# Routed experts behind linear attention on one core: result numbers copied out of the row slots, row loads reordered, constants split, first expert loads moved

## The chip, the cores and the metric

One core of a Trainium2 chip runs the whole program; nothing is shared with other cores. The metric is the device time of one execution in microseconds (us), as the median of three runs. Five engines work side by side, each through its own list of instructions, and wait for each other on semaphores: TensorE (PE, matmuls; PEld its weight loads), VectorE (DVE), ScalarE (ACT), GpSimd (POOL) and SyncE (SP), which here only issues transfers between the core's memory (SBUF) and the device's (HBM).

## What is computed

The input x has 16 sequences of 512 tokens with 128 numbers each: 8192 tokens, all in float32. Each token is normalised to xn, and the output is x plus two branches of xn.

```python
q, k, v = silu(xn @ Wq), silu(xn @ Wk), xn @ Wv          # 16 heads of 8
q, k = lrpe(q, theta), lrpe(k, theta)                    # [t*cos, t*sin], 16 features a head
out = (causal_mask * (q @ k.T)) @ v                      # no softmax
attn = layernorm((out @ Wo) * sigmoid(xn @ G1 @ G2)) * gamma + beta

topw, sel = top_k(xn @ Wg, 3)                            # 3 of 12 experts for each token
cw = softmax(topw)
y_e = gelu(xn @ Wup[e] + bup[e]) @ Wdown[e] + bdown[e]   # 128 -> 512 -> 128
return x + attn + sum_over_chosen(cw * y_e)
```

## The kernel before

The program has four stages.

**Normalise and route (0 to about 83 us).** 16 batches of 512 tokens go through VectorE (statistics), GpSimd (reciprocal square root), ScalarE (the scaling), TensorE (transposes and the router's matmul), back over ScalarE to VectorE (the three best experts of each token). VectorE's loop is `group(i)`, with one of 11 steps of `angles(i)` (sines and cosines for q and k) behind each of the first 11 groups; ahead of the first step, at i == 0, it waits for the constant table and for theta (lines 1107 to 1114). One load brings the whole constant table (`cst`, 841.5 KB). GpSimd and TensorE wait for it too before they begin, and TensorE multiplies G1 and G2 first, which ScalarE copies out (lines 567 to 570, 761 and 762). At the end counts and ranks give every (token, expert) pair a place in a buffer sorted by expert.

**Attention (about 83 to 373 us).** 64 chunks of 128 tokens, four to a batch. For a later chunk SyncE stores the values v of a chunk to `kept_v` (`keep_v`) and loads them back into the blocks of a masked layout, `vmask`, with four small transfers (`load_vmask`, which waits until the store has landed). Meanwhile GpSimd scatters the rows (normalised token, number of the result row, weight) to `rows_sorted` in HBM, 192 indirect transfers, which count up `scattered`. VectorE computes which expert each tile belongs to in batch 14 (`tile_experts`, `tiles_ready`).

**Experts (about 377 to 786 us).** The sorted rows are cut into 90 pair tiles (256 rows) and 23 single tiles (128 rows), each of one expert. Round n has five pair tiles and one single (j = 5), and there are 18 rounds (`ROUNDS_C`); a last partial round has five singles. Tile s = 6n + j uses slot j of a ring of six (`RING`) for expert weights (`ring_w`, 578 KB), rows (`ring_x`) and results (`ring_y`). For each tile:

- SyncE loads the expert (`load_expert`, line 380, after `y_biased` of the tile six before has freed the slot) and the rows (`load_rows`, line 398; L404 for pairs, L402 for singles). `load_rows(n, j)` waits on `y_stored[j]`, until the stores of the tile six before have landed, as these read their row numbers from column D of `ring_x`. `stage_c` of SyncE issues the rows of tile s+4 (`ROWS_AHEAD`) and then the expert of tile s+6.
- TensorE, in iteration s, transposes the rows of tile s+2 (`rows_T`, L709), multiplies tile s+1 up (L720) and tile s down (L731).
- ScalarE applies gelu (L879). VectorE copies the transposed rows (`copy_xT`, L1068), adds the bias (`add_bias`, L1206, after a wait on `y_stored[j]` of the tile six before; it counts `y_biased`) and multiplies by the weight (L1211, which counts `y_ready`). In rounds 1 to 16 it also finishes a batch of the attention branch (`finish`), for which SyncE loads x again (`load_res`, L409).
- GpSimd, after `y_ready`, stores the results with one indirect transfer for 128 rows (L544) that takes its row numbers from `ring_x`; each adds 16 to `y_stored[j]` when it has landed. Ahead of the first tile it raises 8192 variances to the power of -1/2 (L535, helper L462).

Ahead of the first round, and behind all of attention in its queue, SyncE issues experts 0 and 1, waits for `scattered`, then rows 0 to 3, then experts 2 to 5 (lines 392 to 416).

**Combine (786 to 837 us).** The results come back in the order of tokens; VectorE adds three for each token, and the output is stored.

Of the kernel before, what the change touches and what calls it, by code (L numbers as in the profile page):

```python
# [31 lines left out]
P = 128  # L32
# [29 lines left out]
PR = 8  # L62
# [7 lines left out]
ROWS_AHEAD = 4  # L70
# [3 lines left out]
assert ROUNDS_C * (RING - 1) == PAIRS and ROWS_AHEAD < LAST < RING  # L74
# [5 lines left out]
for _name, _width in (("ident", P), ("causal", BLOCKS), ("before", P), ("ones", P), ("pos", S), ("pairmask", 2), ("phase", 1), ("blockdiag", 2 * P), ("slot", SLOT_TILES), ("expert", E),  # L80
                      ("minus_half", 1), ("pad", PT), ("pad_row", PT * PR), ("result", NT)):
    CONSTS[_name] = (_at, _at + _width)
    _at += _width
NCONST = _at

# [50 lines left out]
def build(nc, x, wv_router, g1t, g2, wq2, wk2, theta2, wo, norm_rows, experts, consts, out):  # L136
# [9 lines left out]
    pairs_t = rows_sorted[0:PAIR_ROWS, :].rearrange("(s c p) d -> s p c d", c=MT // P, p=P)  # L146
# [11 lines left out]
    with ExitStack() as ctx:  # L158
# [61 lines left out]
        place = sb("place", [P, NT])  # L220
        pad_terms = sb("pad_terms", [P, PT, 2 * E])
# [35 lines left out]

        consts_loaded, theta_loaded, weights_loaded, gates_loaded, count_w_ready = sems(
# [51 lines left out]
        def _(sp):  # L310
# [26 lines left out]
            sp.dma_start(cst[:], consts).then_inc(consts_loaded, 16)  # L337
            sp.dma_start(theta_sb[:], theta2).then_inc(theta_loaded, 16)
            for b in range(1, 3):
                load_x(b)  # L340
            sp.dma_start(g1t_sb[:], g1t).then_inc(gates_loaded, 16)
            sp.dma_start(g2_sb[:], g2).then_inc(gates_loaded, 16)
            sp.dma_start(wcat[:, 2 * D:CAT], wv_router[:, D:D + E]).then_inc(router_loaded, 16)
            for b in range(3, X_RING):
                load_x(b)
# [40 lines left out]

            stage_b(0)
# [4 lines left out]
            sp.wait_ge(tiles_ready, 1)  # L392
            for j in range(2):
                load_expert(0, j)

            sp.wait_ge(scattered, 16 * (PT + K * NT))

            def load_rows(n, j):

                wait(sp, y_stored[j], stored(n, j))  # L400
                if blocks(n, j) == 1:
                    sp.dma_start(ring_x[j][:, 0, :], at(singles_t, tile_at(n, j) - PAIRS)).then_inc(rows_loaded[j], 16)  # L402
                else:
# [6 lines left out]

            for j in range(ROWS_AHEAD):
                load_rows(0, j)
# [879 lines left out]
```

## Time and profile before

| what | value |
|---|---|
| median of 3 runs | 838.13 us (837.52 to 845.26) |
| profiled execution | 839.01 us, its span 837.2 us |
| TensorE busy in the span | 732.7 us (88%) |
| GpSimd busy | 480.3 us (57%) |
| VectorE busy | 467.1 us (56%) |
| ScalarE busy | 369.5 us (44%) |
| moved | 151.39 MB, mean 181 GB/s |

The span runs from the first to the last instruction; the execution's time has 1.8 us more around it. Times in the trace are counted from the span's start. "Busy" counts the time in which an engine executes something other than register, branch, semaphore and DMA-issuing instructions; the ends of matmuls are modelled. In a list of waits "A <- B" means that A stood idle until B was done. An L with a number is a line of the kernel.

### The profile page before, as it was taken

The numbers are of one execution on the slowest core, as the hardware profiler recorded it, in microseconds if no ns is written. First come the engines' busy times: TensorE is split into PE (matmuls) and PEld (weight loads), VectorE is DVE, ScalarE is ACT, GpSimd is POOL, SyncE is SP. The second block draws the span as 40 slices with busy tenths as digits, with TensorE's granted clock in tenths as the row PEclk, the third lists the DMA queues.
The fourth block names the chain that finished last, engine by engine and source line by source line (L and its number), as shares of the span: only waits on it lengthen the run. The fifth ranks groups of instructions, "written<-read, shape, count | busy, mean of one in ns | idle before, by whom it ended". The sixth has DMA issues, their size and how long they took to land.

```text
span 837.2 us, 30407 instructions
## 1 busy us (share of the span) xinstructions
PE 732.7 (88%) x10905; PEld 672.2 (80%) x10905; DVE 467.1 (56%) x1385; ACT 369.5 (44%) x991; POOL 480.3 (57%) x586
## 2 busy tenths in 40 slices
PE   4994999999999999979899999999999999999400
PEld 3883888988899888868898998998889989989400
DVE  6968566666676666753344444444344444443286
ACT  4773454554455445533344444443444444444200
POOL 5423777787768777507565555555555555555400
PEclk9966899999999999988999999999999999999855
DMA  7531333333333333335777777877777878777499
GB/s 219 176 104 35 101 90 91 99 84 91 95 89 76 97 93 98 85 104 211 244 244 233 242 241 235 241 241 233 233 247 229 265 224 256 244 243 232 136 378 355
DMA packets 149859, 151.39 MB, mean 181 GB/s; under 512 B 50560, under 2 KB 126608, under 8 KB 149824
## 3 DMA queue, kind: packets, MB, share of 16 engines
q1 hardware_dynamic: 136896, 123.78, 49.8%
q0 software_dynamic: 12928, 27.17, 9.1%
q8 instruction: 18, 0.29, 0.2%
q14 instruction: 17, 0.14, 0.1%
HBM read 111.15 MB, written 39.73 MB: 180 GB/s over the span
## 4 chain that ended last, share of the span: by engine, by line
PE 43%; DMA 28%; SPq 9%; issue 7%; DVE 6%; POOL 4%; ACT 1%; POOLq 0%; DVEq 0%; ACTq 0%
PE bank L731 9%; DMA y_rows<-route_buf 9%; DMA route_buf<-rows_sorted 8%; DMA kept_v<-v_sb 6%; SPq L332 5%; PE bank L720 5%; PE e_banks L607 5%; PE e_banks L720 5%; PE bank L592 4%; DMA big<-y_rows 4%; PE bank L678 3%; PE bank L597 2%; PE bank L685 2%; PE bank L673 2%; PE e_banks L709 2%
## 5 line engine op out<-in xcount | busy, mean ns | idle before, releaser
L544 POOL DMA_INDIRECT y_rows<-route_buf x203 | 198.4, 978 | 59.1 <-issue 59.0
L531 POOL DMA_INDIRECT rows_sorted<-big,pos_slot x192 | 188.9, 984 | 61.3 <-issue 60.5
L731 PEld LDWEIGHTS bank<-ring_w_all,energy_sb 128*128 128x128 f32 x1624 | 197.2, 192 | 4.7
L731 PE MATMUL bank<-ring_w_all,energy_sb 128*128 128x128 f32 x1624 | 199.6, 275 | 0.0
L1206 DVE TENSOR_TENSOR route_buf<-bank,ring_w_all 128x256 f32<-128x256 f32 (+1 forms) x113 | 44.9, 398 | 213.8 <-PE bank L731 213.8
L879 ACT ACTIVATE energy_sb<-e_banks,ring_w_all 128x256 f32<-128x256 f32 (+1 forms) x228 | 93.8, 465 | 131.4 <-PE e_banks L720 130.2
L1074 DVE TENSOR_TENSOR energy_sb<-e_banks,cst 128x640 f32<-128x640 f32 x128 | 99.6, 820 | 55.5 <-PE e_banks L607 54.3
L879 ACT ACTIVATE energy_sb<-bank,ring_w_all 128x256 f32<-128x256 f32 (+1 forms) x224 | 83.0, 433 | 101.6 <-PE bank L720 100.8
L720 PE MATMUL e_banks<-silu,ring_w_all 128*128 128x256 f32 (+1 forms) x456 | 107.4, 379 | 0.0
L542 POOL TENSOR_TENSOR turn<-cst 128x1 f32 (+1 forms) x113 | 35.0, 310 | 103.9 <-DVE route_buf L1211 103.4
L720 PE MATMUL bank<-silu,ring_w_all 128*128 128x256 f32 (+1 forms) x448 | 89.9, 344 | 0.0
L720 PEld LDWEIGHTS e_banks<-silu,ring_w_all 128*128 128x128 f32 x456 | 81.8, 193 | 8.9
L607 PE MATMUL e_banks<-roped,km 32*64 32x32 f32 (+3 forms) x4096 | 72.2, 252 | 10.9 <-DVE energy_sb L1074 9.4
L607 PEld LDWEIGHTS e_banks<-roped,km 32*64 32x64 f32 x4096 | 63.5, 133 | 20.5 <-DVE energy_sb L1074 9.6
L720 PEld LDWEIGHTS bank<-silu,ring_w_all 128*128 128x128 f32 x448 | 71.3, 191 | 5.9
L592 PE MATMUL bank<-xt,wqk 128*128 128x128 f32 x512 | 72.5, 287 | 0.6 <-ACT silu L794 0.5
L592 PEld LDWEIGHTS bank<-xt,wqk 128*128 128x128 f32 x512 | 65.0, 199 | 1.3 <-ACT silu L794 0.6
L709 PE MATMUL e_banks<-cst,route_buf 128*128 128x128 f32 x203 | 43.0, 286 | 21.6 <-DMA route_buf<-rows_sorted 21.1
L801 ACT ACTIVATE km<-roped,cst 128x256 f32<-128x256 f32 x128 | 58.2, 506 | 0.0
L1211 DVE TENSOR_SCALAR route_buf<-route_buf 128x128 f32<-128x128 f32 x203 | 53.8, 303 | 4.0
L1068 DVE COPY silu<-e_banks 128x256 f32<-128x256 f32 (+1 forms) x113 | 44.3, 392 | 18.6 <-PE e_banks L709 16.7
L678 PE MATMUL bank<-energy_sb,vmask 128*32 128x128 f32 (+3 forms) x2048 | 51.9, 243 | 0.7 <-DMA vmask<-kept_v 0.7
(130 smaller groups left out, 891.6 us busy)
## 6 DMA issues: line engine op xcount, KB each, us to landing
ring_w_all<-experts SPq DMA_DIRECT2D x113, 578.0 KB, 4.1
big<-y_rows SPq DMA_DIRECT2D x16, 768.0 KB, 8.2
route_buf<-rows_sorted SPq DMA_DIRECT2D x90, 130.0 KB, 3.6
ring_w_all<-x SPq DMA_DIRECT2D x16, 256.0 KB, 3.0
kept_T<-ring_w_all SPq DMA_DIRECT2D x16, 256.0 KB, 2.1
xt<-kept_T SPq DMA_DIRECT2D x64, 64.0 KB
kept_v<-v_sb SPq DMA_DIRECT2D x64, 64.0 KB
vmask<-kept_v SPq DMA_DIRECT2D x256, 16.0 KB
```

The lines of the kernel that those rows point to most:

```text
L531: pool.indirect_dma_start(rows_sorted, bass.IndirectOffsetOnAxis(pos_slot[:, k, t:t + 1], 0), big_rows[:, t, :], None).then_inc(scattered, 16)
L544: pool.indirect_dma_start(y_rows, bass.IndirectOffsetOnAxis(ring_x[j][:, c, D:D + 1].bitcast(U32), 0), ring_y[j][:, c, :], None).then_inc( ...
L592: mm = pe.matmul(QK_BANK[:, i * P:(i + 1) * P], wqk[:, i, :], xt[c][:], start=True, stop=True)
L607: mm = pe.matmul(bank[g][64 * a:64 * a + 64, span(j)], km[c % 2][rows, a, j, :, :].rearrange("p x m -> p (x m)"), roped[c][rows, 2 * a, KW ...
L678: mm = pe.matmul(O_BANK[32 * g:32 * g + 32, KW * j:P], vmask[c][:, j, g:D:G], energy_of(c % 2)[:, g, span(j)], start=(c == 0 and j == 0), ...
L709: mm = pe.transpose(bank[j % 2][:, c * P:(c + 1) * P], ring_x[j][:, c, 0:D], const("ident"))
L720: mm = pe.matmul(bank[2 + 2 * (j % 2) + f // 2][:, (f % 2) * MT:(f % 2) * MT + width], ring_w[j][:, f * P:(f + 1) * P], xT[j % 2][:, 0:wid ...
L731: mm = pe.matmul(bank[6 + j % 2][:, c * D:(c + 1) * D], hid[j % 2][:, f, c * P:(c + 1) * P], ring_w[j][:, W_DOWN + f * D:W_DOWN + (f + 1) ...
L801: op = act.activation(km[c % 2][:, :, :, x, :], roped[c][:, 1:4:2, :].rearrange("p a (j m) -> p a j m", m=KW), ACT.Copy, scale=const("pair ...
L879: op = act.activation(hid[j % 2][:, f, 0:width], bank[2 + 2 * (j % 2) + f // 2][:, (f % 2) * MT:(f % 2) * MT + width], ACT.Gelu, bias=ring ...
L1074: dve.tensor_tensor(energy_of(c)[:, g:g + 2, :], e_banks[:, g:g + 2, 0:BLOCKS], const("causal").unsqueeze(1).broadcast_to([P, 2, BLOCKS]), ...
L1211: op = dve.tensor_scalar(ring_y[j][:, c, :], ring_y[j][:, c, :], ring_x[j][:, c, D + 1:ROW], None, ALU.mult)
```

## The change

Seven edits.

1. A new buffer `result_at` holds the result numbers of each slot. VectorE copies them out of `ring_x` in `add_bias`, ahead of the bias, and GpSimd's stores take them from there.
2. `load_rows(n, j)` waits for `y_ready` of the tile six before instead of `y_stored[j]`. SyncE's `stage_c` issues the expert and then the rows of tile s+6; `ROWS_AHEAD` is gone.
3. In a pair tile partition p takes rows 2p and 2p+1 of the sorted buffer instead of rows p and 128+p.
4. In the last batch of attention SyncE stores values 2 and 3 ahead of the masked loads 1 and 2 instead of behind them, and issues expert 0 behind masked load 1, rows 0 and 1 behind masked load 2 (after `scattered`) and expert 1 behind masked load 3.
5. Rows 2 to 5 are loaded each behind their expert, ahead of the first round.
6. The constant table comes in two loads: its first 129 columns (66 KB) right behind the first x, the rest behind the third x and theta. GpSimd and TensorE wait for the first part alone. VectorE waits for the rest after group 1 instead of group 0, and each step of `angles` comes one group later.
7. The product of G1 and G2 moves to iteration 4 of TensorE's router loop, its copy to iteration 5 of ScalarE's.

```diff
-    pairs_t = rows_sorted[0:PAIR_ROWS, :].rearrange("(s c p) d -> s p c d", c=MT // P, p=P)
+    pairs_t = rows_sorted[0:PAIR_ROWS, :].rearrange("(s p c) d -> s p c d", c=MT // P, p=P)
...
+        result_at = [sb(f"result_at{j}", [P, MT // P], U32) for j in range(RING)]
...
             load_x(0)
-            sp.dma_start(cst[:], consts).then_inc(consts_loaded, 16)
+            sp.dma_start(cst[:, 0:FIRST_CONSTS], consts[:, 0:FIRST_CONSTS]).then_inc(first_consts_loaded, 16)
+            load_x(1)
+            sp.dma_start(wcat[:, 2 * D:CAT], wv_router[:, D:D + E]).then_inc(router_loaded, 16)
+            load_x(2)
             sp.dma_start(theta_sb[:], theta2).then_inc(theta_loaded, 16)
-            for b in range(1, 3):
+            sp.dma_start(cst[:, FIRST_CONSTS:], consts[:, FIRST_CONSTS:]).then_inc(consts_loaded, 16)
+            for b in range(3, X_RING):
                 load_x(b)
...
                 for c in range(CH):
+                    if last and c < 2:
+                        keep_v(b, c + 2)
                     if not (last and c == CH - 1):
                         load_vmask(b + (c + 1) // CH, (c + 1) % CH)
...
-                    if not (last and c >= 2):
+                    if not last:
                         keep_v(b + (c + 2) // CH, (c + 2) % CH)
+                    if last:
+                        first_loads(c)
...
+            def load_rows(n, j):
+
+                wait(sp, y_ready, RING * (n - 1) + j + 1)
...
+            def first_loads(c):
+
+                if c == 0:
+                    sp.wait_ge(tiles_ready, 1)
+                    load_expert(0, 0)
+                if c == 1:
+                    sp.wait_ge(scattered, 16 * (PT + K * NT))
+                    load_rows(0, 0)
+                    load_rows(0, 1)
+                if c == 2:
+                    load_expert(0, 1)
...
-            for j in range(ROWS_AHEAD):
-                load_rows(0, j)
             for j in range(2, RING):
                 load_expert(0, j)
+                load_rows(0, j)
...
             def stage_c(n):
-                for j in range(RING):
-                    load_rows(n + (j + ROWS_AHEAD) // RING, (j + ROWS_AHEAD) % RING)
-                    if not (known(n, ROUNDS_C - 1) and j >= LAST):
-                        load_expert(n + 1, j)
+                for j in range(LAST if known(n, ROUNDS_C - 1) else RING):
+                    load_expert(n + 1, j)
+                    load_rows(n + 1, j)
...
-                        pool.indirect_dma_start(y_rows, bass.IndirectOffsetOnAxis(ring_x[j][:, c, D:D + 1].bitcast(U32), 0),
+                        pool.indirect_dma_start(y_rows, bass.IndirectOffsetOnAxis(result_at[j][:, c:c + 1], 0),
...
+                if b == 4:
+                    pe.wait_ge(gates_loaded, 32)
+                    pe.matmul(bank[6][:, 0:D], g1t_sb[:], g2_sb[:], start=True, stop=True).then_inc(gate_w_done, 1)
...
-                if i == 0:
+                if i == 1:
                     dve.wait_ge(consts_loaded, 16)
                     dve.wait_ge(theta_loaded, 16)
...
-                if i < 11:
-                    angles(i)
+                if 1 <= i < 12:
+                    angles(i - 1)
...
                 wait(dve, y_stored[j], stored(n, j))
                 nb = blocks(n, j)
+                dve.tensor_copy(result_at[j][:, 0:nb], ring_x[j][:, 0:nb, D].bitcast(U32))
                 dve.tensor_tensor(ring_y[j][:, 0:nb, :], bank[6 + j % 2][:, 0:nb * D].rearrange("p (c d) -> p c d", d=D),
```

## Rows read from the trace of the kernel before

**Rows 1.** Windows by stage: us, busy (x instructions) by engine, PEclk, DMA share, GB/s

```profile
83.00:371.00 288.00, 283.42 (x7674) 254.59 (x7662) 189.52 (x363) 141.82 (x411) 204.74 (x216) 0.99 0.34 89
371.00:382.00 11.00, 7.06 (x65) 6.09 (x66) 3.08 (x11) 2.44 (x5) 0.75 (x1) 0.53 0.97 341
382.00:786.00 404.00, 386.05 (x2719) 360.47 (x2717) 176.26 (x537) 175.94 (x450) 241.13 (x315) 1.00 0.75 233
```

**Rows 2.** Waits of TensorE, 400 to 790: us in total, times, longest

```profile
PE e_banks L709 <- DMA route_buf<-rows_sorted: 16.1, 24, 2.1
```

**Rows 3.** Waits of SyncE's queue, 400 to 790: us in total, times, longest

```profile
SPq L404 <- DMA y_rows<-route_buf: 124.8, 64, 4.2
```

**Rows 4.** Chain of waits, 577 to 605: start us, us, what

```profile
577.08 4.96 DMA y_rows<-route_buf
...
585.17 4.06 DMA route_buf<-rows_sorted
...
593.35 1.73 PE e_banks L720 x8
```

**Rows 5.** Timeline of TensorE, starts of L709: start us, us, ..., idle before

```profile
381.76 0.38 PE L709 MATMUL e_banks<-cst,route_buf 128*128 128x128 f32 x2
...
403.20 0.44 PE L709 MATMUL e_banks<-cst,route_buf 128*128 128x128 f32 x2 [2.08 <-DMA route_buf<-rows_sorted]
...
423.81 0.38 PE L709 MATMUL e_banks<-cst,route_buf 128*128 128x128 f32 x2
...
775.24 0.33 PE L709 MATMUL e_banks<-cst,route_buf 128*128 128x128 f32 x1
779.06 0.33 PE L709 MATMUL e_banks<-cst,route_buf 128*128 128x128 f32 x1 [1.70 <-DMA route_buf<-rows_sorted]
```

**Rows 6.** Timeline of TensorE from attention to the experts

```profile
371.21 1.04 PE L673 MATMUL bank<-roped,state_sb 128*32 128x128 f32 x16 [1.95 <-DMA vmask<-kept_v]
...
377.04 1.15 PE L709 MATMUL e_banks<-cst,route_buf 128*128 128x128 f32 x4 [3.73 <-DMA route_buf<-rows_sorted]
...
378.41 3.51 PE L720 MATMUL e_banks<-silu,ring_w_all 128*128 128x256 f32 x8
```

**Rows 7.** Timeline of SyncE's queue over the same stretch

```profile
362.42 1.74 SPq L332 DMA_DIRECT2D vmask<-kept_v  x4
...
366.68 1.74 SPq L332 DMA_DIRECT2D vmask<-kept_v  x4
369.78 1.51 SPq L385 DMA_DIRECT2D ring_w_all<-experts  x2
371.33 1.98 SPq L404 DMA_DIRECT2D route_buf<-rows_sorted  x4
```

**Rows 8.** DMA issues from 366 to 384: count, KB each, median us to landing

```profile
ring_w_all<-experts SPq DMA_DIRECT2D x6, 578.0 KB, 6.0
```

**Rows 9.** Timeline of all engines, what the first loads need

```profile
349.73 0.95 POOL L531 DMA_INDIRECT rows_sorted<-big,pos_slot  x1 [0.30 <-issue]
...
358.30 0.21 DVE L1052 TENSOR_SCALAR tile_expert<-route_buf 1x113 int32<-1x113 f32 x1
...
362.42 0.28 ACT L811 ACTIVATE gate_all<-bank 128x128 f32<-128x128 f32 x1
```

**Rows 10.** Timeline of GpSimd after attention

```profile
381.25 10.56 POOL L462 TENSOR_TENSOR out_rstd<-out_rstd,cst 128x64 f32<-128x64 f32 x1 [30.57 <-DVE out_rstd L1180]
```

**Rows 11.** Timeline of VectorE at the start

```profile
3.53 0.87 DVE L917 BATCH_NORM_STATS2 stat<-ring_w_all 128x6 f32<-128x128 f32 x4 [3.53 <-DMA ring_w_all<-x]
6.18 0.59 DVE L1111 CAST count_w<-cst 128x128 bf16<-128x128 f32 x2 [1.79 <-DMA theta_sb<-theta]
```

**Rows 12.** DMA from 400 to 780: GB/s in 40 slices of 9.5 us

```profile
GB/s 257 205 250 246 225 242 236 233 249 242 265 220 231 238 231 253 237 269 229 236 223 218 259 232 255 210 283 243 228 257 229 244 249 256 230 249 223 229 253 202
```

**Rows 13.** GpSimd's stores, 400 to 780: ns min/median/max; idle before them, us, times

```profile
L544 POOL DMA_INDIRECT y_rows<-route_buf x193: 954/982/1057, 400.1 to 778.9; - x193
...
  issue: 56.9, 192
```

More of the change, by code:

```diff
@@ L69 @@
 RING = 6
-ROWS_AHEAD = 4
 ROUNDS_C = PAIRS // (RING - 1)
 LAST = SLOT_TILES - ROUNDS_C * RING
-assert ROUNDS_C * (RING - 1) == PAIRS and ROWS_AHEAD < LAST < RING
+assert ROUNDS_C * (RING - 1) == PAIRS and LAST < RING
 W_DOWN, W_BUP, W_BDOWN = FF, FF + FB * D, FF + FB * D + FB
@@ L79 @@
 _at = 0
-for _name, _width in (("ident", P), ("causal", BLOCKS), ("before", P), ("ones", P), ("pos", S), ("pairmask", 2), ("phase", 1), ("blockdiag", 2 * P), ("slot", SLOT_TILES), ("expert", E),
-                      ("minus_half", 1), ("pad", PT), ("pad_row", PT * PR), ("result", NT)):
+for _name, _width in (("ident", P), ("minus_half", 1), ("causal", BLOCKS), ("before", P), ("ones", P), ("pos", S), ("pairmask", 2), ("phase", 1), ("blockdiag", 2 * P), ("slot", SLOT_TILES), ("expert", E),
+                      ("pad", PT), ("pad_row", PT * PR), ("result", NT)):
     CONSTS[_name] = (_at, _at + _width)
@@ L84 @@
 NCONST = _at
+FIRST_CONSTS = CONSTS["minus_half"][1]
 def constant_table():
@@ L255, in build @@
         y_got = [big[:, j * S * K:(j + 1) * S * K].rearrange("p (c k d) -> p c k d", k=K, d=D) for j in range(Y_RING)]
+        first_consts_loaded = sem("first_consts_loaded")
         consts_loaded, theta_loaded, weights_loaded, gates_loaded, count_w_ready = sems(
@@ L342, in _ @@
             sp.dma_start(g2_sb[:], g2).then_inc(gates_loaded, 16)
-            sp.dma_start(wcat[:, 2 * D:CAT], wv_router[:, D:D + E]).then_inc(router_loaded, 16)
-            for b in range(3, X_RING):
-                load_x(b)
             for dst, src in ((wcat[:, 0:D], wv_router[:, 0:D]), (wqk[:, 0:4:2, :], wq2), (wqk[:, 1:4:2, :], wk2),
@@ L385, in load_expert @@
                 sp.dma_start(ring_w[j], at(experts, e)).then_inc(expert_loaded[j], 16)
+            def load_rows(n, j):
+                wait(sp, y_ready, RING * (n - 1) + j + 1)
+                if blocks(n, j) == 1:
+                    sp.dma_start(ring_x[j][:, 0, :], at(singles_t, tile_at(n, j) - PAIRS)).then_inc(rows_loaded[j], 16)
+                else:
+                    sp.dma_start(ring_x[j], at(pairs_t, tile_at(n, j))).then_inc(rows_loaded[j], 16)
+            def first_loads(c):
[8 more added lines that the diff above has]
+                    load_expert(0, 1)
             stage_b(0)
@@ L391, in _ @@
             stage_b(B - 1)
[L392 to L403, printed above, removed]
-                    sp.dma_start(ring_x[j], at(pairs_t, tile_at(n, j))).then_inc(rows_loaded[j], 16)
             def load_res(b, to):
@@ L431, in _ @@
             stage_c(ROUNDS_C - 1)
-            for j in range(ROWS_AHEAD, LAST):
-                load_rows(ROUNDS_C, j)
             for j in range(RING):
@@ L458, in _ @@
         def _(pool):
-            pool.wait_ge(consts_loaded, 16)
+            pool.wait_ge(first_consts_loaded, 16)
             def rsqrt(out, width):
@@ L566, in _ @@
         def _(pe):
-            pe.wait_ge(consts_loaded, 16)
-            pe.wait_ge(gates_loaded, 32)
-            pe.matmul(bank[6][:, 0:D], g1t_sb[:], g2_sb[:], start=True, stop=True).then_inc(gate_w_done, 1)
+            pe.wait_ge(first_consts_loaded, 16)
             def transpose_rows(b):
@@ L760, in _ @@
             act.preload_act_table(ACT.Silu)
-            act.wait_ge(gate_w_done, 1)
-            act.copy(wcat[:, D:2 * D], bank[6][:, 0:D]).then_inc(gate_w_ready, 1)
             def normalise(b):
@@ L821, in _ @@
                 copy_logits(b)
+                if b == 5:
+                    act.wait_ge(gate_w_done, 1)
+                    act.copy(wcat[:, D:2 * D], bank[6][:, 0:D]).then_inc(gate_w_ready, 1)
                 if b == 8:
```

## The prediction

> **What bounds the kernel now.** I read the windows by stage first [rows 1]. From 382 to 786 us (the expert stage) TensorE is busy 386 of 404 us at granted clock 1.00, VectorE 176, ScalarE 176, GpSimd 241: TensorE sets the pace, and only what makes it wait is worth anything there. In attention (83 to 371) it is busy 283 of 288. Between them, in the 11 us from 371 to 382, it is busy only 7.1, at a mean clock of 0.53: the lower level for nearly all of it.
>
> Second, whom TensorE waited for in the expert stage: one line, the transposes of a tile's rows (L709), for the load of those rows, 24 times, 16.1 us [rows 2]. Third, why those loads are late: SyncE's queue stood 124.8 us at L404, waiting for stores of results [rows 3]. The load of tile s+6 may not overwrite its slot while the store of tile s still reads its result numbers there. The chain of waits shows one turn of that loop [rows 4]: a store issued at 577.08 lands 4.96 later, SyncE works through what is queued (a row load, an expert, a load of x), the next row load goes out at 585.17 and lands 4.06 later, at 589.23, where the chain goes on with L709.
>
> Fourth, the true price of the waits, from the starts of L709 in TensorE's timeline [rows 5]. Six tiles with no wait between their starts take 423.81 - 403.20 = 20.61 us (five pairs, one single). From 381.76 to 775.24 lie 18 such rounds in 393.48 us, 21.86 each. At 20.61 they would be 371.0, and 369.9 since the last round ends in singles (1.1 less). So 23.6 us are lost, and the wait of 1.70 at 779.06 makes it 25.3. That is more than the idle time of [rows 2], since work that would run ahead is held up with each wait. I keep 16.1 and 25.3 as the ends and take 25, because the round without a wait is itself measured.
>
> **The stage boundary.** TensorE waits 1.95 us for the last masked values (371.21), then 3.73 us for the first rows (377.04), and its first eight matmuls with the first expert (L720, 378.41) take 3.51 us [rows 6]; in the chain eight of them take 1.73 [rows 4]. SyncE's queue shows why: the last masked load is issued from 366.68 to 368.42, and only then come two experts and four row loads [rows 7]. In that burst an expert takes 6.0 us to land [rows 8].
>
> **Part by part.**
>
> *Result numbers copied out, row loads six ahead.* VectorE gets 113 copies of 128 x 1 or 2 numbers. The trace shows none; a small instruction took 0.21 us [rows 9], two casts of 128 x 128 took 0.59 [rows 11], so 0.2 to 0.3 each. VectorE is busy 176 of 404 us [rows 1], and TensorE fills a result bank again only two tiles (over 5 us) later, so the copy is hidden: 0. Without that cover it would be 23 to 34 us. In return a row load waits for VectorE's y_ready of tile s instead of the store. It goes out about 1 us after it, behind one expert load, and its rows are wanted at the start of iteration s+4, some 10 us later; a row load took 4.06 to 5.7 [rows 4, 6, 7]. SyncE issues an expert in about 1.4 us and rows in 0.5 [rows 7], 1.9 a tile against 3.7. So the wait goes: **-25 us** (16.1 to 25.3). Next in line are the expert loads, wanted a tile later than the rows, so not late. VectorE now meets the store itself in add_bias, but six tiles (20 us) after it. The one long delay of stores is GpSimd's power of 10.56 us, at 381.25 [rows 10], now from about 375 to 386: the first store lands by 393, and its slot is wanted at tile 6's bias, at about 399. So 0.
>
> *Two rows side by side.* Packets of 520 B become half as many of 1040 B, in loads that are a seventh of the bytes and are no longer waited for: 0.
>
> *First loads in the last batch.* SyncE's new order is: values 2, masked 1, expert 0, values 3, masked 2, rows 0 and 1, masked 3, expert 1. Its new waits are met: the table of experts is ready at 358.5, the last scatter went out at 349.73 [rows 9]. Masked loads stand 4.26 us apart, so masked 1 ran from about 358.2; with values 2 ahead of it, it ends at about 360.6. Two experts took from 368.42 to 371.29, 1.4 each: expert 0 until 362.0. Values 3 are ready at 362.70 [rows 9], out by 363.2; masked 2 to 364.9 (before 364.2); two row loads to 365.9; masked 3 to 367.7 (before 368.4); expert 1 to 369.1. So masked 3 comes some 0.7 us earlier, attention ends at 371.5 to 372.5 (about 373.3 before: 377.04 less 3.73), rows 0 and 1 are there, and expert 0's matmuls start at about 372.4 instead of 378.41. At the full clock, which fell in the stretch with the two waits, they end at 374.1. Rows of tile 2 leave behind experts 1 and 2; the burst of before took 7.2 us from its first expert (369.8) to its first rows (377.04), so 368.7 + 7.2 = 375.9, a new wait of 1.8 us. Before, this point was 381.76 [rows 5]: **-5.9 us**. Bounds: -4 (the lower clock, masked values late), -7.6 (no wait for tile 2).
>
> The rows show a load landing later the fuller the queue is (6.0 us in the burst). The Trainium skill, DMA: Bandwidth & Descriptors, Issuing engines are not separate DMA queues, says that every transfer runs on the same 16 engines and interleaves; this speaks against an expert between the masked loads. By it masked 2 and 3 land behind expert 0, and the step gives what rival 2 gives.
>
> *Constants in two loads.* VectorE waits 1.79 us, until 6.18, for constants and theta [rows 11]. Now GpSimd and TensorE start on 66 KB, but two loads of x (512 KB) come ahead of the rest of the table, which at 240 KB/us (1098 KB by 6.18, from about 1.6) to 341 [rows 1] is 1.5 to 2.1 us later. VectorE does group 1 ahead of its wait, about 1.2 us (statistics 0.87 [rows 11], means about 0.3), and one step of the angles less before group 2, 0.3 to 0.6. They cancel: **0** (-0.5 to +1). The gate matmul and its copy move to iterations 4 and 5 and are hidden under VectorE, the fullest engine of the first 40 us.
>
> *Sum:* the profiled execution took 839.0 us (span 837.2), 0.9 above the median of 838.1, and a difference carries over: 838.1 - 25 - 5.9 + 0 = **807 us**.
>
> **The rivals.**
> 1. *The transfers become the bound.* A round moves 6 x 578 + 5 x 130 + 65 + 256 KB in and 11 x 64 KB out, 5.27 MB; in 20.6 us that is 256 GB/s. The stage moves 233 at a share of 0.75 [rows 1], but slices of it reach 283 [rows 12], against this rival. If only 245 were had, a round would take 21.5 and the stage would win 18 x 0.36 = 6.5: 838.1 - 6.5 - 5.9 = 826. Chance 0.10. The Trainium skill, DMA: Bandwidth & Descriptors, Specifications, gives a core about 358 GB/s of HBM; by that figure, an estimate, a round needs 14.7 us and there is room.
> 2. *Expert 0 holds up the masked values.* If masked 3 lands as late as before (371.2), attention ends no earlier; rows 0 and 1 are there all the same, and 4 of the 5.9 us are left, or 2 if masked 2 is late as well: 809 to 811. For it: 578 KB in front. Against: 3 to 4 us lie between. Chance 0.15.
> 3. *The change doesn't do what it says:* the row load, now queued behind the next expert's wait for y_biased, goes out no earlier where it matters, and only the boundary gains: 832. Against it: y_biased of a tile comes before its y_ready. Chance 0.04.
> 4. *Slower: GpSimd's stores set the pace.* VectorE must now find the store of tile s landed before tile s+6's bias. GpSimd's 241 us are 13.1 a round, and 11 stores have 0.3 us of issue each ahead of them [rows 13]: 16.4 against 20.6. It decides once a store grows by 0.38 us, and makes the kernel slower than before from 0.54; at 0.65 a round takes 23.6 and the kernel 807 + 18 x 3.0 = 861. The 193 stores took 954 to 1057 ns [rows 13]; that narrow spread beside all that VectorE does today speaks against it. Chance 0.03. The Trainium skill, SBUF — State Buffer, Who interferes with whom, says that VectorE's copies in a two-port mode lock out GpSimd's writing of descriptors; by it the new copy could lengthen a store.
>
> **How the numbers follow.** The forecast has 0.68, the rivals 0.10, 0.15, 0.04 and 0.03. The range takes the forecast's bounds, which hold rival 2: 838.1 - 25.3 - 7.6 - 0.5 = 804.7, and 838.1 - 16.1 - 4 + 1 = 819; I widen the lower end by 3 us for the matmuls that now start warm at the stage's begin, and set 802 and 820. One per cent (8 us) is about what a measurement of this kernel can tell from no change: faster takes the forecast and rivals 1 and 2 (0.93), less 0.02 for what I have not seen: 0.91; same 0.05; slower 0.04.
>
> **What would show it.** TensorE's waits for rows near zero after the first tiles, SyncE's row loads no longer waiting for stores, rounds of 20.6 us, the first expert's matmuls at about 372, and a wait of 1 to 2 us for the rows of tile 2. The prediction is wrong if rounds stay near 21.9, if VectorE waits for stores in add_bias, if expert loads show among TensorE's waits, or if attention's last chunk waits longer for its masked values.

## The result, and the profile after

The changed kernel takes 809.62 us (median of 4 runs, 807.84 to 812.0), the kernel before, run beside it, 838.3 us: a ratio of 0.9631, 95% interval 0.9592 to 0.967. Each ratio and its interval come from fast runs alone and are not the quotient of the two medians (0.9658 here). The profiled execution of the changed kernel took 808.0 us with a span of 806.2; before, 839.0 and 837.2. The prediction was 807, range 802 to 820. By the medians the gain is 28.7 us, by the profiled executions 31.0. Later runs on other chips gave the same kernel 0.9644 (0.9586 to 0.9702) and 0.964 (0.9613 to 0.9668); each ratio here is against the kernel before on the same chip, which took 838 to 849 us.

The span is 31.0 us shorter. It divides at two points that both traces have, the transposes of tile 2 and of tile 112: tile 2 is reached 4.5 us earlier, the stage from tile 2 to tile 112 is 26.5 shorter (372.75 against 399.25), and behind it nothing changed (56.2 us to the end in both). Tile 112 in the kernel before, whose tile 2 is in [rows 5]:

```profile
781.01 0.27 PE L709 MATMUL e_banks<-cst,route_buf 128*128 128x128 f32 x1
```

Windows of the changed kernel by stage (columns as in [rows 1]):

```profile
83.00:371.00 288.00, 281.81 (x7646) 253.18 (x7646) 189.75 (x361) 141.84 (x411) 204.77 (x216) 1.00 0.34 91
371.00:377.50 6.50, 4.33 (x64) 3.60 (x65) 3.55 (x14) 3.12 (x6) 0.03 (x1) 1.00 0.88 272
377.50:750.00 372.50, 372.50 (x2678) 354.14 (x2677) 181.64 (x639) 173.30 (x441) 238.55 (x309) 1.00 0.79 255
```

In the expert stage TensorE is busy throughout, 372.50 of 372.50 us, at a DMA share of 0.79 and 255 GB/s, where [rows 1] had 386 of 404 and 233. In the boundary the granted clock is 1.00, where it was 0.53.

All waits of TensorE from 350 to 770 us (us in total, times, longest; "issue" means that TensorE stood idle and waited for nothing that the profile shows):

```profile
PE bank L683 <- DMA vmask<-kept_v: 1.6, 1, 1.6
PE e_banks L614 <- issue: 1.5, 1, 1.5
PE e_banks L719 <- DMA route_buf<-rows_sorted: 0.5, 1, 0.5
```

The 24 waits for rows of [rows 2] (L709 there, L719 here) have become one of 0.5, for tile 2. SyncE's queue shows the cause removed; its waits from 390 to 760:

```profile
SPq L394 <- DVE route_buf L1217: 155.1, 104, 2.3
SPq L447 <- DMA y_rows<-route_buf,result_at: 12.6, 2, 11.3
SPq L402 <- DVE route_buf L1222: 0.6, 3, 0.2
```

The row loads (L402) wait 0.6 us in all, against 124.8 in [rows 3], and no longer for a store. What SyncE now waits for, ahead of the expert loads (L394), is the bias of the tile six before, which is as early as a slot of weights can be free.

TensorE's timeline, the boundary and then three starts of L719 far apart:

```profile
365.52 0.94 PE L614 MATMUL e_banks<-roped,km 32*64 32x128 f32 x54
367.99 0.32 PE L614 MATMUL e_banks<-roped,km 32*64 32x32 f32 x10 [1.53 <-issue]
...
372.54 0.68 PE L683 MATMUL bank<-roped,state_sb 128*32 128x128 f32 x16 [1.60 <-DMA vmask<-kept_v]
373.00 0.81 PE L688 MATMUL bank<-energy_sb,vmask 128*32 128x128 f32 x32
373.74 0.66 PE L719 MATMUL e_banks<-cst,route_buf 128*128 128x128 f32 x4
...
374.78 1.97 PE L730 MATMUL e_banks<-silu,ring_w_all 128*128 128x256 f32 x8
377.27 0.41 PE L719 MATMUL e_banks<-cst,route_buf 128*128 128x128 f32 x2 [0.53 <-DMA route_buf<-rows_sorted]
...
418.41 0.38 PE L719 MATMUL e_banks<-cst,route_buf 128*128 128x128 f32 x2
...
438.96 0.38 PE L719 MATMUL e_banks<-cst,route_buf 128*128 128x128 f32 x2
...
750.02 0.27 PE L719 MATMUL e_banks<-cst,route_buf 128*128 128x128 f32 x1
```

A round takes 438.96 - 418.41 = 20.55 us, and (418.41 - 377.27) / 2 = 20.57 from the first one on. Attention's last masked matmuls end at 373.81 (373.00 + 0.81), 0.5 us later than before, with two gaps of TensorE in the last batch. Rows 0 and 1 are there at once (373.74), the first expert's matmuls take 1.97 instead of 3.51 [rows 6], and tile 2 starts at 377.27 instead of 381.76 [rows 5].

SyncE's queue over the same stretch, beside [rows 7]:

```profile
358.57 3.00 SPq L336 DMA_DIRECT2D vmask<-kept_v  x4
362.62 0.37 SPq L394 DMA_DIRECT2D ring_w_all<-experts  x1
363.03 0.43 SPq L330 DMA_DIRECT2D kept_v<-v_sb  x1
363.51 2.08 SPq L336 DMA_DIRECT2D vmask<-kept_v  x4
365.64 1.77 SPq L402 DMA_DIRECT2D route_buf<-rows_sorted  x2
367.74 1.76 SPq L336 DMA_DIRECT2D vmask<-kept_v  x4
370.26 1.48 SPq L394 DMA_DIRECT2D ring_w_all<-experts  x2
```

The order is that of the change, but masked 3 leaves from 367.74 to 369.50, about 1.1 us later than before. Masked 1 took 3.00 us here. The kernel before had needed more than 1.74 for that load too, just ahead of the stretch in [rows 7]:

```profile
358.17 2.55 SPq L332 DMA_DIRECT2D vmask<-kept_v  x4
```

VectorE's timeline at the start, beside [rows 11], and its first masked energy (attention's first chunk), which is taken here as the end of the first stage:

```profile
10.64 0.36 DVE L1121 CAST count_w<-cst 128x128 bf16<-128x128 f32 x2 [4.61 <-DMA cst<-consts]
...
11.31 0.16 DVE L916 TENSOR_SCALAR shift<-mv 128x4 f32<-128x4 f32 x1
...
64.64 1.55 DVE L1084 TENSOR_TENSOR energy_sb<-e_banks,cst 128x640 f32<-128x640 f32 x2
```

VectorE waits for the table until 10.64 (before 6.18), and its group 2 starts at 11.31 instead of 8.52. In the kernel before these two stood at:

```profile
8.52 0.16 DVE L906 TENSOR_SCALAR shift<-mv 128x4 f32<-128x4 f32 x1
...
65.21 1.55 DVE L1074 TENSOR_TENSOR energy_sb<-e_banks,cst 128x640 f32<-128x640 f32 x2
```

The DMA issues of the first 12 us say how long the rest of the table was under way (count, KB each, us to landing; 841.5 KB took 4.6 before):

```profile
cst<-consts SPq DMA_DIRECT2D x1, 777.0 KB, 6.8
```

Yet the first stage ends at 64.64, before at 65.21. The new copy, in VectorE's groups by line (390 to 760; busy us, mean ns, idle before):

```profile
L1216 DVE COPY result_at<-route_buf 128x2 uint32<-128x2 uint32 (+1 forms) x110 | 21.0, 191 | 178.2 <-PE bank L741 178.2
```

GpSimd's stores in the same stretch, beside [rows 13] (ns min/median/max):

```profile
L554 POOL DMA_INDIRECT y_rows<-route_buf,result_at x202: 954/982/1337, 389.7 to 756.4; - x101
```

A copy takes 0.19 us, and VectorE is idle 178.2 us ahead of the copies, only for TensorE's results and never for a store. The stores' median is 982 ns, as before; the longest took 1337, before 1057.

### The profile page after: what moved, and what is told of

It reads as the page before. It is cut to its first block, busy times and chain, and to the rows that moved or that the text cites. A ratio compares the mean times of both kernels' runs of the same rounds, so it can differ in the third digit from the quotient of the medians.

```text
span 806.2 us, 30563 instructions
## 1 busy us (share of the span) xinstructions
PE 716.1 (89%) x10905; PEld 663.2 (82%) x10905; DVE 475.3 (59%) x1498; ACT 369.6 (46%) x991; POOL 480.4 (60%) x586
## 2 busy tenths in 40 slices
DMA packets 138483, 151.39 MB, mean 188 GB/s; under 512 B 50576, under 2 KB 115232, under 8 KB 138448
## 4 chain that ended last, share of the span: by engine, by line
PE 72%; DMA 11%; SPq 6%; DVE 5%; issue 3%; ACT 2%; POOL 1%; POOLq 0%; ACTq 0%
PE bank L741 22%; PE e_banks L730 12%; PE bank L730 10%; PE e_banks L614 5%; PE bank L599 5%; DMA kept_v<-v_sb 5%; DMA big<-y_rows 4%; SPq L336 4%; PE bank L688 3%; PE e_banks L719 3%; PE bank L695 3%; PE bank L604 3%; PE bank L683 2%; PE bank L671 1%; PE bank L622 1%
## 5 line engine op out<-in xcount | busy, mean ns | idle before, releaser
L554 POOL DMA_INDIRECT y_rows<-route_buf,result_at x203 | 198.8, 979 | 58.8 <-issue 56.6
L1216 DVE COPY result_at<-route_buf 128x2 uint32<-128x2 uint32 (+1 forms) x113 | 21.5, 190 | 186.0 <-PE bank L741 186.0
L730 PE MATMUL e_banks<-silu,ring_w_all 128*128 128x256 f32 (+1 forms) x456 | 105.4, 374 | 0.1
L614 PE MATMUL e_banks<-roped,km 32*64 32x64 f32 (+3 forms) x4096 | 72.5, 252 | 11.8 <-DVE energy_sb L1084 8.0
L614 PEld LDWEIGHTS e_banks<-roped,km 32*64 32x64 f32 x4096 | 63.7, 133 | 21.5 <-DVE energy_sb L1084 8.2
L1103 DVE TENSOR_TENSOR roped<-silu,rot 128x512 f32<-128x512 f32 x64 | 45.7, 714 | 8.0 <-ACT silu L801 6.3
L688 PEld LDWEIGHTS bank<-energy_sb,vmask 128*32 128x32 f32 x2048 | 48.8, 139 | 1.9
```

The costliest lines, as they stand in the source:

```text
L554: pool.indirect_dma_start(y_rows, bass.IndirectOffsetOnAxis(result_at[j][:, c:c + 1], 0), ring_y[j][:, c, :], None).then_inc(y_stored[j], 16)
L614: mm = pe.matmul(bank[g][64 * a:64 * a + 64, span(j)], km[c % 2][rows, a, j, :, :].rearrange("p x m -> p (x m)"), roped[c][rows, 2 * a, KW ...
L688: mm = pe.matmul(O_BANK[32 * g:32 * g + 32, KW * j:P], vmask[c][:, j, g:D:G], energy_of(c % 2)[:, g, span(j)], start=(c == 0 and j == 0), ...
L730: mm = pe.matmul(bank[2 + 2 * (j % 2) + f // 2][:, (f % 2) * MT:(f % 2) * MT + width], ring_w[j][:, f * P:(f + 1) * P], xT[j % 2][:, 0:wid ...
L1103: dve.tensor_tensor(roped[c][:].rearrange("p (a i) s -> p a i s", a=2), silu[:].rearrange("p (a i) s -> p a i s", a=2), rot[:, :, c * P:(c ...
```

## The experiments

Theory A: the loss of the expert stage is the row load's wait for the store, whole. Rivals: the order of SyncE's queue (the row load in front of or behind the expert), the layout of pairs. For the boundary: the early loads win what the wait for the first rows and the low clock cost; rival: expert 0 in front of the masked loads gives part of it back. Theory D: the late constants are taken up later in the first stage; rival: they cost 2 to 3 us of the total.

**The store's wait put back**, all else as changed:

```diff
-                wait(sp, y_ready, RING * (n - 1) + j + 1)
+                wait(sp, y_stored[j], stored(n, j))
```

> The changed kernel with one line undone: a row load waits again until the stores of the tile six before have landed, though nothing reads the slot any more. Theory A (the wait for the store was the whole loss of the expert stage): rounds of 20.55 us go back to 21.9 or more, TensorE waits for rows some 16 us or more in all, and the kernel takes 809.6 + 25 = 832 to 838 us. Rival B (the order, expert ahead of rows and six tiles ahead, made the gain, and the wait is hidden in it): rounds stay at 20.6 and the time stays within 4 us of 809.6.

Measured: 838.71 us, ratio 0.9954 (0.9918 to 0.9991). Waits of TensorE from 400 to 790:

```profile
PE e_banks L719 <- DMA route_buf<-rows_sorted: 14.7, 20, 2.1
```

Waits of SyncE's queue over the same stretch:

```profile
SPq L402 <- DMA y_rows<-route_buf,result_at: 157.0, 65, 5.2
SPq L400 <- DMA y_rows<-route_buf,result_at: 22.4, 16, 5.0
```

This one line brings [rows 2] and [rows 3] back. From tile 2 to tile 112 it takes 398.04 us, against 372.75: 25.3 more, for 14.7 us of idle TensorE. So the wait is nearly the whole loss of the stage (25.3 of 26.5 us), the new order without it brings at most the rest, and idle time understates the loss, as [rows 5] had said. The total agrees: this kernel has every other edit and gains only 0.5% by them, about 4 us.

**The row edits alone** (edits 1 and 2 on the kernel before):

```diff
-                wait(sp, y_stored[j], stored(n, j))
+                wait(sp, y_ready, RING * (n - 1) + j + 1)
...
+            for j in range(ROWS_AHEAD, RING):
+                load_rows(0, j)
...
```

> The kernel before with edits 1 and 2 alone: result numbers copied out, row loads wait for y_ready and go out six tiles ahead (rows 4 and 5 of the first round behind the first experts). Pair layout, last batch of attention, constants and gates stay as before. Theory A: the expert stage wins its whole 25 to 26.5 us, 838.3 - 26 = 812 us, with rounds of 20.55. Rival (the layout with half the packets carries a part of it): rounds of 20.8 or more and 816 us or more. The start of the first expert's matmuls stays at 378.

Measured: 817.18 us, 0.97 (0.9642 to 0.9758); tile 2 to tile 112 in 372.71. TensorE's timeline at its boundary:

```profile
376.75 0.81 PE L677 MATMUL bank<-energy_sb,vmask 128*32 128x128 f32 x32
382.35 1.13 PE L708 MATMUL e_banks<-cst,route_buf 128*128 128x128 f32 x4 [4.79 <-DMA route_buf<-rows_sorted]
...
383.70 3.00 PE L719 MATMUL e_banks<-silu,ring_w_all 128*128 128x256 f32 x8
386.54 0.38 PE L708 MATMUL e_banks<-cst,route_buf 128*128 128x128 f32 x2
```

The two edits give the stage in full without the others, and nothing of the boundary: 4.79 us of waiting for the first rows, the first expert at 3.00 us, and 8.98 us from the end of the masked matmuls (377.56) to tile 2.

**The constants in one load again** (edits 6 and 7 undone):

```diff
-            sp.dma_start(cst[:, 0:FIRST_CONSTS], consts[:, 0:FIRST_CONSTS]).then_inc(first_consts_loaded, 16)
+            sp.dma_start(cst[:], consts).then_inc(consts_loaded, 16)
...
-                if i == 1:
+                if i == 0:
...
-                if 1 <= i < 12:
-                    angles(i - 1)
+                if i < 11:
+                    angles(i)
```

The gate matmul and its copy go back too; those lines are left out here.

> The changed kernel with edits 6 and 7 undone: one load of the constant table behind the first x, theta, gates and angles as before. In the changed kernel VectorE waited for the constants until 10.64 us instead of 6.18, and its second group began at 11.31 instead of 8.52. Theory C (the split costs 2.8 us, hidden in the profiled run by a better matmul clock from 43 to 60 us): 809.6 - 2.7 = 807 us, with VectorE's wait ending at 6.2. Rival D (the delay is taken up later in the first stage, whose end is set by something else): within 1 us of 809.6.

Measured: 809.99 us, 0.9613 (0.9557 to 0.9668), which cannot be told from the changed kernel; but the interval is over 9 us wide, so a cost of 2 to 3 us cannot be excluded either. Group 2 starts at 8.87, so the 2.4 us of delay are the split's; but the first masked energy came at 66.69, not earlier than 64.64. TensorE's mean granted clock from 40 to 60 us, late in the first stage, differs too: 0.68 before, 0.81 here, 0.91 in the changed kernel. It does not explain the end: in four other traces with two loads it was 1.00, and there the first masked energy came latest, at 69.03 to 70.62. This kernel's window:

```profile
40.00:60.00 20.00, 19.45 (x99) 17.89 (x98) 11.82 (x109) 15.61 (x43) 5.29 (x10) 0.81 0.27 97
```

**The first loads behind attention again** (edits 4 and 5 undone):

```diff
-                    if last and c < 2:
-                        keep_v(b, c + 2)
...
-                    if last:
-                        first_loads(c)
...
+            sp.wait_ge(tiles_ready, 1)
+            for j in range(2):
+                load_expert(0, j)
+            sp.wait_ge(scattered, 16 * (PT + K * NT))
+            for j in range(4):
+                load_rows(0, j)
...
```

> The changed kernel with edits 4 and 5 undone: the last batch of attention and the first loads as before (experts 0 and 1, rows 0 to 3, experts 2 to 5, rows 4 and 5, all behind attention). Theory E (the boundary gave 4.5 us: rows of tile 2 transposed at 377.3 instead of 381.8): 809.6 + 4.5 = 814 us. Rival F (the 4.5 us are partly the earlier front of the profiled execution): 811 to 812. TensorE waits about 1.9 us for the last masked values, and the gap of 1.5 us inside the third chunk of the last batch, which the changed kernel shows with nothing to wait for, should be gone if the expert's load causes it, and stay if it does not.

Measured: 817.74 us, 0.9722 (0.9668 to 0.9776). Waits of TensorE from 350 to 780:

```profile
PE e_banks L711 <- DMA route_buf<-rows_sorted: 3.6, 1, 3.6
PE bank L675 <- DMA vmask<-kept_v: 1.9, 1, 1.9
PE e_banks L606 <- issue: 0.4, 1, 0.4
```

The wait of [rows 6] is back (3.6), and from the masked matmuls to tile 2 it takes 7.47 us instead of 3.46. The gap of TensorE in the third chunk of the last batch has shrunk from 1.53 to 0.43. By the ratios the two edits are worth 0.9% (0.9722 against 0.9631), more than the 4.5 us expected, but each interval reaches some 4 us to either side.

**The old layout of pairs** (edit 3 undone):

```diff
-    pairs_t = rows_sorted[0:PAIR_ROWS, :].rearrange("(s p c) d -> s p c d", c=MT // P, p=P)
+    pairs_t = rows_sorted[0:PAIR_ROWS, :].rearrange("(s c p) d -> s p c d", c=MT // P, p=P)
```

> The changed kernel with edit 3 undone: partition p takes rows p and 128+p again, packets of 520 B. Theory A (the layout gives nothing, as the rows are no longer waited for): from the transposes of tile 2 to those of tile 112 it takes 372.7 us as in the changed kernel, no waits for rows after the first tiles, and the time stays within the spread of the changed kernel. Rival (twice the packets make the transfers late): waits for rows or experts come back, 375 us or more for that stretch.

Measured: 813.8 us, 0.9646 (0.9578 to 0.9714), beside 0.9644 for the changed kernel on the same chip; tile 2 to tile 112 in 372.72, no wait for rows. The layout took 11,376 packets away (149,859 to 138,483 on the pages) and gives nothing that can be measured.

**Two other orders of the first loads.** Masked 1 to 3 ahead of all first loads:

```diff
-                if c == 0:
+                if c == CH - 1:
                     sp.wait_ge(tiles_ready, 1)
-                    load_expert(0, 0)
-                if c == 1:
                     sp.wait_ge(scattered, 16 * (PT + K * NT))
                     load_rows(0, 0)
                     load_rows(0, 1)
-                if c == 2:
+                    load_expert(0, 0)
+                    load_rows(0, 2)
                     load_expert(0, 1)
...
```

> The changed kernel with the last batch ordered otherwise: values 2, masked 1, values 3, masked 2, masked 3, and only then rows 0 and 1, expert 0, rows 2, expert 1, expert 2, rows 3 and so on. Theory G (expert 0 and the row loads ahead of masked 3 cost attention the 1.6 us wait for masked 3, and the traffic of expert 0 the gap of 0.8 to 1.5 us inside the third chunk): the gap falls to 0.5 us or less as in the run with first loads behind attention, the wait for masked 3 to 0.5 or less, and attention ends 2 to 3 us earlier; the first expert's matmuls then wait for expert 0, and tile 2 is transposed 1 to 2 us earlier than in the changed kernel. Rival H (the gap has nothing to do with the traffic): it stays at 0.8 or more.

Measured: 815.23 us, 0.9649 (0.9585 to 0.9712). Waits of TensorE from 350 to 780:

```profile
PE bank L683 <- DMA vmask<-kept_v: 1.9, 1, 1.9
PE e_banks L730 <- DMA ring_w_all<-experts: 1.2, 1, 1.2
PE bank L730 <- DMA ring_w_all<-experts: 0.6, 1, 0.6
```

The gap is gone, but the wait for the last masked values is not: 1.9 us with no expert and no rows in front of them. So expert 0 is not needed for that wait. How much it adds cannot be told: in the eight traces with the changed kernel's boundary, gap and wait together are 1.4 to 3.1 us. Tile 2 was expected 1 to 2 us earlier; it starts 3.93 us behind the masked matmuls, against 3.63 in the changed kernel beside it.

Expert 0 behind masked 1 as in the change, the rows behind masked 3:

```diff
-                if c == 1:
+                if c == CH - 1:
                     sp.wait_ge(scattered, 16 * (PT + K * NT))
                     load_rows(0, 0)
                     load_rows(0, 1)
-                if c == 2:
+                    load_rows(0, 2)
                     load_expert(0, 1)
...
```

> The changed kernel with expert 0 where it is, behind masked 1, but rows 0, 1 and 2 together behind masked 3, ahead of expert 1. Theory G: the gap in the third chunk stays (expert 0 is in flight), the wait for masked 3 shrinks from 1.6 to 0.5 us or less, and tile 2, whose rows no longer stand behind experts 1 and 2, is transposed right behind the first expert's matmuls, 1 to 2 us earlier than in the changed kernel, with a possible wait for expert 1. Rival: the wait for masked 3 stays, as its own store is what lands late.

Measured: 812.23 us, 0.9623 (0.9571 to 0.9675). TensorE waits for no masked values and for no rows, and tile 2 starts 2.78 us after the masked matmuls; its waits from 350 to 780:

```profile
PE e_banks L615 <- issue: 1.6, 1, 1.6
PE bank L684 <- DVE gate_all L1092: 0.5, 1, 0.5
```

What is left ahead of attention's end is the gap and a wait of 0.5 us that is not for a load. The changed kernel ran beside these three:

> The changed kernel itself, beside the others on one chip: ratio to the kernel before about 0.963, the gap in the third chunk 0.8 to 1.5 us, the wait for masked 3 about 1.6 us, 3.5 us from attention's last matmul to the transposes of tile 2.

Measured: 813.47 us, 0.9644 (0.9586 to 0.9702). The four intervals overlap, so none of the orders is shown to be better in time. From the timelines and waits of the traces (us; the waits are those of the last batch):

| kernel | masked matmuls to tile 2 | TensorE's gap | its wait for masked values |
|---|---|---|---|
| before | 8.45 | none | 1.95 |
| row edits alone | 8.98 | none | 2.2 |
| first loads back | 7.47 | 0.4 | 1.9 |
| changed (three runs) | 3.46, 3.63, 4.29 | 1.5, 1.1, 1.2 | 1.6, 1.4, 1.5 |
| five other kernels with its boundary | 2.78 to 3.96 | 0.8 to 1.5 | none to 1.6 |
| masked first | 3.93 | none | 1.9 |
| rows behind masked 3 (this kernel and the last one below) | 2.78, 3.67 | 1.6, 0.3 | none, 2.9 |

The same boundary spreads from 2.78 to 4.29 us from trace to trace, so neither the 2.78 of the last order nor its missing wait can be put down to the order.

**Eight more copies in each tile**, each into a scratch buffer of its own (unused by the result):

```diff
                 dve.tensor_copy(result_at[j][:, 0:nb], ring_x[j][:, 0:nb, D].bitcast(U32))
+                for k in range(8):
+                    dve.tensor_copy(more_at[j][:, k, 0:nb], ring_x[j][:, 0:nb, D].bitcast(U32))
...
```

> Eight more copies of the result numbers in every tile, each into a scratch buffer of its own, between the copy and the bias: VectorE's path from the last matmul of a tile to its results grows by some 8 x 0.19 = 1.5 us. The theory (the copy is hidden, since TensorE fills the bank again only two tiles later and rows load six tiles ahead): tile 2 to tile 112 stays at 372.7 us, no wait for rows, 0.99 to 1.01 of the changed kernel. Rival (the copy lies on the path, and the kernel without it would be some 20 us faster): 113 x 1.5 = 170 us more, rounds of 29.8 us.

Measured: 818.07 us, 0.9641 (0.9606 to 0.9675); tile 2 to tile 112 in 372.96. VectorE's groups by line from 400 to 760:

```profile
L1219 DVE COPY more_at<-route_buf 128x2 uint32<-128x2 uint32 (+1 forms) x858 | 74.9, 181 | 0.0
...
L1217 DVE COPY result_at<-route_buf 128x2 uint32<-128x2 uint32 (+1 forms) x108 | 18.2, 169 | 116.4 <-PE bank L742 116.3
```

Some 75 us of copies more cost 0.2 us of the stage. That is 0.7 us a tile, and the cover that was named for the copy (a bank is filled again only two tiles later) holds for it; VectorE still idles 116 us for TensorE. The stores do not grow with it either: their median is 982 ns, the longest 1331.

**The rest of the table right behind its first part:**

```diff
             sp.dma_start(cst[:, 0:FIRST_CONSTS], consts[:, 0:FIRST_CONSTS]).then_inc(first_consts_loaded, 16)
+            sp.dma_start(cst[:, FIRST_CONSTS:], consts[:, FIRST_CONSTS:]).then_inc(consts_loaded, 16)
             load_x(1)
...
-            sp.dma_start(cst[:, FIRST_CONSTS:], consts[:, FIRST_CONSTS:]).then_inc(consts_loaded, 16)
```

> The rest of the table is issued right behind its first part, ahead of the loads of x 1, of the router's columns, of x 2 and of theta. Theory (the table came late, at 10.64 us, because of its place in the queue and the loads around it): VectorE stops waiting for constants at about 6.2 to 7.5, group 2 starts at 8 to 9. Rival (the split itself makes the table slow, 777 KB in rows cut at column 129): the wait still ends after 9.5 us. The total is expected within 1% of the changed kernel by both, as the delay of the first groups is taken up later.

Measured: 819.77 us, 0.964 (0.9612 to 0.9667). VectorE's waits in the first 12 us:

```profile
DVE stat L927 <- DMA ring_w_all<-x: 7.6, 2, 3.9
DVE count_w L1121 <- DMA theta_sb<-theta: 0.4, 1, 0.4
```

The wait ends late, as by the rival, but not for the table, so neither holds. The table landed 6.1 us after its issue at 1.75, at about 7.9, so its place had made it late; but now the second load of x comes at 8.85, and theta, 1 KB behind them, at 10.16. Group 2 starts at 10.83 all the same. The lateness moves from one load to the next. With two loads group 2 started at 10.40 to 11.75 in ten traces (mean 11.0), with one load at 8.52 to 9.77 in four (mean 9.0). That the split costs some 2 us there is shown; why the same bytes come later in two loads stays open.

**Constants in one load, and rows behind masked 3**, the two that looked best joined:

```diff
-            sp.dma_start(cst[:, 0:FIRST_CONSTS], consts[:, 0:FIRST_CONSTS]).then_inc(first_consts_loaded, 16)
+            sp.dma_start(cst[:], consts).then_inc(consts_loaded, 16)
...
-                if c == 1:
+                if c == CH - 1:
...
```

> The constants in one load and the gate matmul where they were before, and in the last batch expert 0 behind masked 1, rows 0 to 2 behind masked 3 and ahead of expert 1. If the two add up: group 2 of the router at 8.9 instead of 11.3, boundary (last masked matmul to tile 2's rows) 2.8 instead of 3.5, tile 2 to tile 112 in 372.7; 1 to 3 us less than the changed kernel beside it, ratio 0.995 to 0.999 of it. Rival (the first stage gives the 2.5 us back as before, and the boundary gains nothing that lasts): no difference that the interval can tell from zero.

Measured: 818.11 us, 0.9616 (0.9588 to 0.9644). The changed kernel, for the third time, beside it:

> The changed kernel as it is, beside the three others on the same chip: 0.96 of the kernel before, tile 2 to tile 112 in 372.7 us, group 2 at about 11.3, the wait of VectorE for constants to about 10.6, the gap of TensorE in the third chunk of the last batch 1 to 1.6 us.

Measured: 820.78 us, 0.964 (0.9613 to 0.9668). The intervals overlap by half, and this time the trace of the joined kernel has 2.9 us of waits for masked values in the last batch. A better version is not shown. Group 2 started at 8.96, but the first masked energy came at 65.66, and in the three kernels with two loads beside it at 65.26, 66.95 and 69.14: the first stage varies more from run to run than what the constants cost.

## Why the prediction came out as it did

By the profiled executions the gain is 839.0 - 808.0 = 31.0 us, the sum said 30.9. That it fits to 0.1 us is luck: two terms were mis-sized by 1.5 and 1.4 us in opposite directions, and one step failed without a loss in the total that could be shown.

- **Rows six ahead, -25: mechanism right, size 26.5.** The wait for the store was the loss: putting it back alone costs 25.3, and the row edits alone bring 372.71. The round measured 20.55 where the prediction took 20.61 from one round without a wait; eighteen times 0.06 is 1.1 of the 1.2 us between 26.5 and the 25.3 that it had worked out.
- **First loads in the last batch, -5.9: measured -4.5.** From the masked matmuls to tile 2 it takes 5.0 us less (8.45 to 3.46), but these end 0.5 later. The step that failed is "masked 3 comes some 0.7 us earlier, attention ends at 371.5 to 372.5". The prediction took its issue times from the shorter ones in [rows 7] (1.74 for a masked load, 0.5 for rows); the 2.55 for masked 1 in the same trace was not among them. The queue took 3.00 for masked 1, 2.08 for masked 2 and 1.77 for two row loads, masked 3 left at 369.50 instead of 367.7, and attention ended at 373.81. So the first expert started at 374.78, not 372.4. A part came back: the wait for tile 2's rows was 0.53, not 1.8. That rows 0 and 1 would be there and that the clock would stay at its higher level held: the matmuls of the first expert took 1.97 instead of 3.51, at a granted clock of 1.00.
- **Rival 2, expert 0 holds up the masked values,** gave the boundary that was measured (-4; its 809 to 811 hold the median) and, as far as the runs show, not by its mechanism: with masked 2 and 3 in front of everything the wait was 1.9 all the same, and in the kernel with the early table, which has expert 0 and the rows in front, there was none. What goes with expert 0 in flight is the gap in TensorE's own instructions: 0.3 to 1.6 us in the ten traces with it, against none in three and 0.4 in one without. In the change it lies ahead of the wait for masked 3, which would have been longer without it. That expert 0 adds some of the lateness is not excluded.
- **Constants in two loads, 0: the step failed; in the total no loss is shown.** The table was to come 1.5 to 2.1 us later than 6.18; it came 4.5 later, at 10.64, and group 2 was 2.8 late instead of even. The prediction counted only the two loads of x in front. The loads of x issued behind it were moved beside it: 2.43 MB had been moved by 10.6 us, where the table and all that was issued ahead of it are 1.66 MB. The delay cannot be seen in the total: with one load and with two the ratios are 0.9613 and 0.9631. Their intervals of some 4 us to either side would hide 2 us, so the 0 is not refuted, and not shown. Nor does the first stage settle it: it ends at 65.21 to 66.69 in four traces with one load, at 64.39 to 70.62 in ten with two. The granted clock from 40 to 60 us was 0.68 to 0.81 with one load and 0.72 to 1.00 with two, and the stage ended latest where it was 1.00. Where the delay goes stays open.
- **Copy of the numbers, 0 and layout, 0: right,** by the eight more copies and by the old layout. The copy took 0.19 us, the estimate was 0.2 to 0.3.
- **The other rivals fell.** The transfers were no bound: 255 GB/s at a share of 0.79 carried rounds of 20.55. The stores kept 982 ns, with eight more copies a tile too, and VectorE never waited for one. The change did what it says.

## What to carry to other kernels

Ask of each load which reader really keeps its buffer: here four bytes a row, read late by a store, held up a whole slot, and a copy of 0.19 us on an engine with idle time freed it. Price a wait in a pipeline from the distance between equal starts with and without it (25.3 us), not from the idle time it shows (14.7). Before putting more into a queue, take the long issue times that the trace shows nearby (2.55 us here) and not the short ones (1.74), and expect little of cutting a load at the head of a full queue: the lateness only moved on.

## What the runs showed of the hardware

**A gap in TensorE's instructions that no semaphore explains.** In eleven of fourteen traces the last 10 of the 64 matmuls of L614 in one chunk of the last batch start 0.3 to 1.6 us late, released by "issue", that is, by nothing that the profile shows. The DMA view has queues of kind "instruction". In the changed kernel, from 365.6 to 366.2 us (packets, MB, share of 16 engines):

```profile
q8 instruction: 1, 0.02, 9.2%
q14 instruction: 2, 0.02, 7.2%
```

The same view in finer slices: the last q14 transfer ahead of the gap's end starts at 365.8, and TensorE goes on at 367.99. In the eleven traces with the gap TensorE goes on 0.7 to 2.2 us after that start. What differs with expert 0 in flight is the start itself: in the four traces without it the q14 transfer starts 0.8 to 1.1 us ahead of the chunk's first matmul of L614, in the ten with it between 0.4 ahead and 0.8 behind. That is how code looks that arrives late. That the load of 578 KB holds it up fits, but is not shown, and which engine q14 feeds the trace does not say. The Trainium skill, Runtime: NRT & Kernel Launch, Instruction fetch mechanics, says that a sequencer fetches its next page by a DMA queue of its own while it executes, which mostly hides the cost. If the gap is such a fetch, up to 1.6 us of it showed here.

**Issue times on SyncE's queue are no constant.** Four masked loads took 1.74 us in [rows 7] and 2.55 a little earlier in the same trace, 3.00 and 2.08 in the changed kernel, and 2.66 to 2.78 (three times) in the kernel with the row edits alone, which has no early expert. What lengthens them was not settled.
